# Experts for two sequences at once, one pool of eight PSUM banks, normalisation on VectorE, padded gates and a new order

## Chip, cores and metric

The kernel runs on all 8 cores of one Trainium2 chip. Each core works on its own four of the 32 sequences, with no traffic between cores. The metric is the device time in microseconds of the slowest core.

## The reference

```python
# x, ctx: (32, 128, 128); layer 0, then layer 1, each on the layernormed x with a residual
x = x + attention0(layernorm(x), ctx)     # 16 heads of 8, rotary, full softmax, output projection
x = x + experts(layernorm(x))             # 8 experts (128 -> 256 -> 128, relu), top 2 of a softmax gate
x = x + attention1(layernorm(x), ctx)     # 16 heads of 8, rotary, keys of the last 65 positions, biases
x = x + bitlinear_ffn(layernorm(x))       # 128 -> 512 -> 128, ternary weights, 8-bit tokens, gelu
```

This condenses the reference: its functions are `_L0_xattn_ref`, `_L0_ffn_ref`, `_L1_xattn_ref` and `_L1_ffn_ref`, with a layernorm ahead of each and the result added to x. All activations are f32. Every expert is computed for every token and weighted with its gate, which is zero for six of eight.

## The kernel before

The work of a core is 8 attention units u (layer u // 4, sequence u % 4), the experts of 4 sequences, and the last feed-forward of 4 sequences. The code is written for Bass by hand: one list of steps for each engine (at the end of each engine's block, such as `first_warm(9); project_k(0); turn_xn(0)`), and semaphores between them. `need` waits for a semaphore unless an earlier wait of the engine, or the table `COVERED`, makes it superfluous. An engine works strictly in the order of its list.

A unit goes as follows. `norm_stats`, `norm_moments` and `norm_eps` on DVE (L1033 to L1041), `norm_rstd` (a power) and `normalise` on POOL (L516, L521), `turn_xn` on PE (L656), a copy by ACT, `project_q` (L667), rotary by DVE and POOL. `scores(u, half)` (L701) makes the scores of two groups of four heads: each half is two matmuls over 32 rows of the array, half 0 on rows 0 to 63, half 1 on rows 64 to 127, with 512 columns each. `maxima(u, half)` on DVE (L1119) reads them. The maxima are turned (`turn_max`, L710) and `scores_turned(u, half)` (L728, L732) makes the transposed scores less the maximum, which `exps(u, half)` on ACT (L938) turns into weights. `weighted` (L746), `turn_o` (L756), `denominators` and `divide` on DVE, `turn_on` (L762), `project_out` (L770) and `residual` on DVE (L1161) end the unit. In layer 1 the masks are added by small matmuls into the same banks (L679).

Both kinds of scores live in two PSUM tiles of two banks each, A[0] for half 0 and A[1] for half 1. The other four banks are `general`, and the table `BANKS` lists each one's users in turn: each user waits until its predecessor has been read (`RELEASES`). `RINGS` does the same for A.

The experts run in groups. Here a group is one sequence: `moe_turn_x(g)` (L778), `moe_logits(g)` (L787), `moe_hidden(g, e, c)` (L798, one matmul of 128 columns for half c of expert e), `moe_relu` on ACT (L969), `moe_out(g, e)` (L819, two matmuls for a sequence), and `moe_add(g, e)` on DVE (L1214), which multiplies with the gate `comb[g]` and adds to X. `moe_top` and `moe_gate` on DVE make the gates. The gates are transposed beside expert 2 (L815) and multiplied with the biases b2 beside expert 5 (L817): gatesT and b2 have 8 rows.

The weights of the last feed-forward are made ternary on POOL (`ternary_round`, `ternary_low`, `ternary_high`, L566 to L575), for which DVE and PE give the scale (`weight_sums`, `weight_scales`). The feed-forward of sequence s is `ffn_normalise` (POOL, L521), `ffn_x_max`, `ffn_unit`, `ffn_inverse`, `ffn_round_x`, `ffn_quant_x` (DVE), `ffn_turn_x` (L826), `ffn_up` (L833), `ffn_hidden` (DVE), `ffn_gelu` (ACT), `ffn_h_max` (DVE), `ffn_round` (ACT), `ffn_quant_h` (DVE), `ffn_turn_h` (L839), `ffn_h_out` (ACT, L993), `ffn_down` (L847), `ffn_out` (DVE) and the store.

A matmul in f32 is two passes in the trace, so a row with x4 holds two of them.

Of the kernel before, what the change touches and what calls it, by code (L numbers as in the profile page):

```python
# [6 lines left out]
BF16 = mybir.dt.bfloat16  # L7
# [23 lines left out]
GROUPS = ((0, 1), (1, 1), (2, 1), (3, 1))  # L31
# [24 lines left out]
        "k_cosined": (1, 2), "loaded_early": (16,), "loaded_last": (16,), "q_cosined": (1, 2, 3, 4),  # L56
        "st_ps": (2, 4, 6, 8), "w_rounded": (2,), "xnT_ps": (1, 2, 3, 4, 5, 6), "xn_ready": (5, 6, 7, 8)
    },
    "PE": {
        "bias_summed": (1,), "consts_small": (4,), "exp_ready": (7, 8, 16), "f_hpre": (2, 3, 4), "f_out": (1, 2),  # L60
        "f_xq": (1,), "ktm_early": (4, 8, 12), "ktm_first": (1,), "ktm_ready": (1, 2, 3, 4), "m_comb": (1, 2, 3, 4),
        "m_h_sb": (3, 35, 53), "m_y_added": (12, 29, 31, 38, 39), "max_ready": (1, 11, 12), "ms_ready": (3, 4, 6),
        "nmT_sb": (3, 4, 6, 8), "oT_sb": (5,), "onT_sb": (1, 2, 6), "on_ready": (1, 5), "q_read": (2, 4, 6, 7, 8),
        "qtm_first": (1,), "qtm_ready": (1, 2, 3, 4, 5, 6), "sel_ready": (1,), "v_copied": (1, 2, 3, 5, 6, 7),
        "w_ternary": (2,), "wabs_ready": (2,), "x_done": (5, 7, 8), "xnT_sb": (3,), "xn_ready": (5,)
# [70 lines left out]
def build(nc, t, out):  # L136
    ctx = ExitStack()
    with ctx:
# [300 lines left out]
        def home(*user):  # L439
            return general[HOME[user]]  # L440

# [981 lines left out]
```

## Time and profile before

| | us |
|---|---|
| median of 3 runs | 129.28 |
| lowest, highest | 129.0, 129.98 |
| profiled execution, its own time | 128.91 |
| span of the slowest core in it (core 6) | 127.1 |
| spans of the 8 cores | 124.2 to 127.1 |

The span is from the first to the last instruction of a core; the profiled execution's own time has 1.8 us around it. The trace is of core 6. All times below count from the start of its span.

### The profile page before, as it was taken

To read this page: it belongs to the slowest core of one execution; us is meant where nothing else is said; L and a number is where in the kernel's file an instruction comes from. 1 tells how busy PE (TensorE), PEld (TensorE's weight loads), DVE (VectorE), ACT (ScalarE), POOL (GpSimd) and SP (SyncE) were. 2 spreads that over 40 slices of the span, in tenths; PEclk is the share of its full clock that TensorE was granted. 3 is DMA by queue.
4 is the path that set the end of the run, shared out by engine and by line. 5 is a ranking of instruction groups with operands and counts; after the bars stand their busy time and mean duration, and the time that the engine had idled before them with its cause. 6 is when DMAs were issued, how large, how long until landed. Compare 5 with 4: busy or idle time off the path is not lost.

```text
span 127.1 us, 2811 instructions; the slowest of 8 cores (124.2 to 127.1 us)
## 1 busy us (share of the span) xinstructions
PE 110.6 (87%) x1089; PEld 75.6 (59%) x1089; DVE 79.6 (63%) x296; ACT 62.6 (49%) x161; POOL 56.4 (44%) x90
## 2 busy tenths in 40 slices
PE   6679988999989999998999999999999899554371
PEld 2168633654457887896998877894655456211141
DVE  0137698559836576794644698672918546987952
ACT  4014664362266945566565334516071488434780
POOL 8946782605369000461040290019999255181000
PEclk9999999999999999999999999999999999965555
DMA  3999990000000000000000000000000000000001
GB/s 79 165 308 335 311 340 29 5 0 3 8 3 0 0 5 0 0 0 0 5 0 0 3 5 0 0 0 5 0 0 5 0 5 0 0 0 0 23 21 41
DMA packets 2045, 5.42 MB, mean 43 GB/s; under 512 B 232, under 2 KB 1264, under 8 KB 1776
## 3 DMA queue, kind: packets, MB, share of 16 engines
q1 hardware_dynamic: 1744, 4.72, 12.0%
q10 hardware_dynamic: 288, 0.53, 1.9%
q8 instruction: 8, 0.13, 0.4%
q14 instruction: 5, 0.04, 0.1%
HBM read 4.98 MB, written 0.26 MB: 41 GB/s over the span
## 4 chain that ended last, share of the span: by engine, by line
PE 65%; DVE 15%; POOL 6%; DMA 5%; ACT 3%; issue 2%; POOLq 1%; SPq 0%
PE bank L798 11%; PE bank L819 10%; PE A L732 8%; PE A L701 8%; DMA second<-in_second 5%; PE bank L746 5%; PE bank L623 4%; PE A L679 3%; PE A L728 3%; PE bank L667 3%; DVE nmax L1119 3%; POOL rstd L516 3%; DVE absmax L1283 2%; DVE hpre L1278 2%; PE bank L770 2%
## 5 line engine op out<-in xcount | busy, mean ns | idle before, releaser
L969 ACT ACTIVATE hid<-bank,third 128x128 f32<-128x128 f32 x64 | 20.6, 365 | 15.0 <-PE bank L798 9.7
L1119 DVE TENSOR_REDUCE nmax<-A 128x8 f32<-128x1024 f32 x16 | 19.1, 1217 | 6.5 <-PE A L701 6.4
L938 ACT ACTIVATE PT<-A 128x1024 f32<-128x1024 f32 x16 | 16.1, 1026 | 10.6 <-PE A L732 10.6
L798 PE MATMUL bank<-xgT,w 128*128 128x128 f32 x128 | 21.1, 289 | 0.2
L516 POOL TENSOR_TENSOR rstd<-var_eps,minus_half 128x1 f32<-128x1 f32 x16 | 9.1, 568 | 24.6 <-DVE var_eps L1041 24.5
L819 PE MATMUL bank<-w,hid 128*128 128x128 f32 x128 | 19.4, 280 | 0.0
L798 PEld LDWEIGHTS bank<-xgT,w 128*128 128x128 f32 x128 | 17.3, 191 | 2.6 <-issue 1.0
L1214 DVE SCALAR_TENSOR_TENSOR X<-bank,comb,X 128x128 f32<-128x128 f32 x32 | 11.1, 348 | 10.2 <-PE bank L819 9.3
L819 PEld LDWEIGHTS bank<-w,hid 128*128 128x128 f32 x128 | 16.5, 192 | 1.3 <-issue 0.8
L732 PE MATMUL A<-qTm,kT 32*128 32x512 f32 x64 | 14.3, 615 | 0.0
L701 PE MATMUL A<-kTm,qT 32*128 32x512 f32 x64 | 13.2, 627 | 0.6 <-POOL qT L543 0.6
L543 POOL TENSOR_TENSOR qT<-qcs 128x128 f32<-128x128 f32 x7 | 3.2, 453 | 18.7 <-DVE qcs L1049 14.9
L746 PE MATMUL bank<-PT,V 128*32 128x128 f32 x256 | 10.1, 278 | 0.0
L746 PEld LDWEIGHTS bank<-PT,V 128*32 128x32 f32 x256 | 6.1, 109 | 4.7 <-issue 3.5
L1033 DVE BATCH_NORM_STATS2 stats<-X 128x6 f32<-128x128 f32 x16 | 4.7, 292 | 5.4 <-DMA X<-in_x 5.1
L556 POOL TENSOR_TENSOR qTm<-qT,early 128x512 f32<-128x512 f32 x7 | 7.3, 1038 | 0.3
L521 POOL TENSOR_SCALAR xn<-X,moments,rstd 128x128 f32<-128x128 f32 x8 | 6.5, 813 | 0.3
L679 PE MATMUL A<-third,layer 32*128 32x128 bf16 x128 | 5.7, 216 | 0.8 <-ACT PT L938 0.7
L538 POOL TENSOR_TENSOR kT<-kcs 128x256 f32<-128x256 f32 (+1 forms) x4 | 3.4, 838 | 6.7 <-DVE kcs L1049 5.7
L728 PE MATMUL A<-nmT,sel 32*128 32x128 bf16 x128 | 6.0, 215 | 0.4 <-DVE nmax L1119 0.4
L944 ACT COPY oT<-bank 128x256 f32<-128x256 f32 x8 | 3.0, 371 | 6.3 <-PE bank L746 6.3
L701 PEld LDWEIGHTS A<-kTm,qT 32*128 32x128 f32 x64 | 4.2, 184 | 2.3 <-POOL qT L543 0.9
(129 smaller groups left out, 196.3 us busy)
## 6 DMA issues: line engine op xcount, KB each, us to landing
w<-in_w SPq DMA_DIRECT2D x2, 1024.0 KB, 10.4
last<-in_last SPq DMA_DIRECT2D x1, 896.0 KB, 15.6
layer<-in_layer SPq DMA_DIRECT2D x1, 644.0 KB, 13.6
early<-in_early ACTq DMA_DIRECT2D x1, 324.0 KB, 5.3
third<-in_third SPq DMA_DIRECT2D x1, 308.0 KB, 7.3
out_x<-yout SPq DMA_DIRECT2D x4, 64.0 KB, 1.6
early<-in_ctx_rest ACTq DMA_DIRECT2D x1, 192.0 KB, 7.0
second<-in_second SPq DMA_DIRECT2D x1, 192.0 KB, 6.9
```

What stands on the lines that cost most here:

```text
L516: pool.tensor_tensor(rstd[:, ln, s:s + 1], var_eps[:, ln, s:s + 1], minus_half[:, :], ALU.pow).then_inc(rstd_ready[ln], 1)
L679: pe.matmul(A[half][:, i, :, 32 * b:32 * b + 32], table[row(g), b, :], identb[row(g), row(g)].unsqueeze(1).broadcast_to([32, RM, 32]), sta ...
L701: mm = pe.matmul(A[half][:, i, :, :], qT[u][row(g), :], kTm[row(g), u, :, :], start=(L == 0), stop=True, skip_group_check=True)
L728: pe.matmul(A[half][:, i, m, :], sel[row(g), m, :], nmT[u][row(g), :], start=(L == 0 and m == 0), stop=False, skip_group_check=True)
L732: mm = pe.matmul(A[half][:, i, :, :], kT[row(g), u, :], qTm[u % QTM][row(g), :, :], start=False, stop=True, skip_group_check=True)
L746: mm = pe.matmul(home("o", u)[32 * m:32 * m + 32, (i == 3) * 128:(i == 3) * 128 + 128], V[:, at:at + 32], PT[u % 2][half][:, i % 2, m, :], ...
L798: pe.matmul(home("hid", g, e, c)[:, 0:n * 128], w1[:, e, c * 128:(c + 1) * 128], xgT[g][:, :, :], start=True, stop=True).then_inc(m_h_ps, 1)
L819: mm = pe.matmul(y, hid[(g * E + e) % HIDS][:, c, b, :], w2[:, e, c, :], start=(c == 0), stop=(c == NCH - 1), skip_group_check=True)
L938: act.activation(PT[u % 2][half][:, :, :, :], A[half][:, :, :, :], ACT.Exp, scale=SCALE).then_inc(exp_ready, 1)
L969: act.activation(hid[(g * E + e) % HIDS][:, c, 0:n, :], home("hid", g, e, c)[:, 0:n * 128].rearrange("p (b q) -> p b q", b=n), ACT.Relu, b ...
L1119: dve.tensor_reduce(nmax[u][:, 2 * half:2 * half + 2, :], A[half][:, :, :, :], AX.X, ALU.max, negate=True).then_inc(max_ready, 1)
L1214: dve.scalar_tensor_tensor(x, Y[:, b * 128:(b + 1) * 128], comb[g][:, b, e:e + 1], x, ALU.mult, ALU.add).then_inc(m_y_added, 1)
```

## The change

GROUPS becomes ((0, 2), (2, 1), (3, 1)): the experts of sequences 0 and 1 run together, with 256 columns in each matmul of `moe_hidden` and 256 in each `moe_relu`; `moe_out` and `moe_add` still have a matmul pair and an add for each sequence. All eight PSUM banks are one pool of four pairs; scores take any pair, other users any bank. `normalise`, `moe_normalise` and `ffn_normalise` go from POOL to DVE. b2 and gatesT get 128 rows, which POOL first sets to zero, and the load of b2 waits for that. The load of the rest of the context goes from ACT's queue to SP's, behind `second` and a wait for POOL's first large memset; there are 8 warm matmuls and not 9. The lists of all engines and the table of waits are new.

```diff
-GROUPS = ((0, 1), (1, 1), (2, 1), (3, 1))
+GROUPS = ((0, 2), (2, 1), (3, 1))
...
+        ("s", 0, 0), ("s", 1, 0), ("st", 0, 1), ("st", 1, 1), ("st", 2, 0), ("st", 3, 0), ("xg", 0),
...
-RINGS = [
...
-        b2 = sb("b2", [E, D])
+        b2 = sb("b2", [128, D])
...
-        gatesT = sb("gatesT", [E, G, 128])
+        gatesT = sb("gatesT", [128, G, 128])
...
-        A = [ps(f"A{h}", [128, 2, RM, 128]) for h in range(2)]
-        general = [ps(f"bank{i}", [128, 512]) for i in range(len(BANKS))]
+        pairs = [ps(f"pair{i}", [128, 2, 512]) for i in range(4)]
...
         def home(*user):
-            return general[HOME[user]]
+            return pairs[HOME[user] // 2][:, HOME[user] % 2, :]
+        def home_pair(*user):
+            return pairs[HOME[user] // 2][:, :, :].rearrange("p i (m k) -> p i m k", m=RM)
...
         def bank_free(eng, *user):
-            wait_free(eng, BANKS[HOME[user]], user)
+            for users in BANKS:
+                if user in users:
+                    wait_free(eng, users, user)
...
             sp.dma_start(second[:, :], t["second"]).then_inc(loaded_second, 16)
+            sp.wait_ge(split_zeroed, 1)
+            sp.dma_start(early[:, EARLY:], t["ctx_rest"]).then_inc(loaded_ctx_rest, 16)
...
-            sp.dma_start(b2[:, :], t["b2"]).then_inc(loaded_w2, 16)
+            sp.wait_ge(pads_zeroed, 2)
+            sp.dma_start(b2[0:E, :], t["b2"]).then_inc(loaded_w2, 16)
...
+            def pad_zero():
+                pool.memset(b2[:, :], 0.0).then_inc(pads_zeroed, 1)
+                pool.memset(gatesT[:, :, :], 0.0).then_inc(pads_zeroed, 1)
...
-                ring_free(pe, "s", u, half)
+                bank_free(pe, "s", u, half)
+                A = home_pair("s", u, half)
...
-                act.dma_start(early[:, EARLY:], t["ctx_rest"]).then_inc(loaded_ctx_rest, 16)
...
+            def normalised(dst, ln, s):
+                dve.wait_ge(rstd_ready[ln], s + 1)
+                return dve.tensor_scalar(dst, X[:, s, :], moments[:, ln, s, 0:1], rstd[:, ln, s:s + 1],
+                                          ALU.subtract, ALU.mult)
...
-                dve.tensor_reduce(nmax[u][:, 2 * half:2 * half + 2, :], A[half][:, :, :, :], AX.X, ALU.max, negate=True
+                dve.tensor_reduce(nmax[u][:, 2 * half:2 * half + 2, :], home_pair("s", u, half), AX.X, ALU.max, negate=True
...
-                        dve.tensor_copy(gatesT[:, b, :], beside[0:E, b, :]).then_inc(m_y_added, 1)
+                        dve.tensor_copy(gatesT[0:E, b, :], beside[0:E, b, :]).then_inc(m_y_added, 1)
```

The order, first on PE in layer 1, from the first half of unit 6's scores (qT6) to the first half of unit 5's turned scores (nmT5, qTm1). Rows of L679, or L673 after the change, are the masks. Before:

```order
L701 MATMUL A0<-kTm,qT6 128x512 x2
L679 MATMUL A1<-third,layer1 128x4x32 [waits exp_ready]
L679 MATMUL A1<-third,layer1 128x4x32 x7
L701 MATMUL A1<-kTm,qT6 128x512 x2
L656 MATMUL bank3<-second,xn1 128x128 [waits wstep,xn_ready]
L746 MATMUL bank1<-PT00,V 32x128 x8
L667 MATMUL bank3<-xnT1,layer1 128x128 [waits xnT_sb]
L667 MATMUL bank3<-xnT1,layer1 128x128
L679 MATMUL A0<-third,layer1 128x4x32 [waits max_ready]
L679 MATMUL A0<-third,layer1 128x4x32 x7
L728 MATMUL A0<-nmT5,sel 128x128 x8
L732 MATMUL A0<-qTm1,kT 128x512 x2
```

And after:

```order
L673 MATMUL pair1<-third,layer1 128x4x32 [waits q_ready]
L673 MATMUL pair1<-third,layer1 128x4x32 x7
L696 MATMUL pair1<-kTm,qT6 128x512 x2
L673 MATMUL pair3<-third,layer1 128x4x32 [waits exp_ready]
L673 MATMUL pair3<-third,layer1 128x4x32 x7
L696 MATMUL pair3<-kTm,qT6 128x512 x2
L673 MATMUL pair0<-third,layer1 128x4x32 [waits m_y_added,nmT_sb]
L673 MATMUL pair0<-third,layer1 128x4x32 x7
L724 MATMUL pair0<-nmT5,sel 128x128 x8
L728 MATMUL pair0<-qTm1,kT 128x512 x2
L673 MATMUL pair2<-third,layer1 128x4x32 x8
L724 MATMUL pair2<-nmT5,sel 128x128 x8
```

Before, half 0 is always in A0 and half 1 in A1, and each of the three halves shown waits for a reader. After, the four halves (two of scores, two of turned scores) are in four pairs, and the last one names no wait. The transposition of xn7, a half of weighted(4) and the projection of q7 stood between the two units and now come later.

Second, on PE at the program's end: the products of sequences 2 and 3 of the last feed-forward (hq0 and hqT0 belong to sequence 2, hq1 and hqT1 to sequence 3), before:

```order
L839 MATMUL bank1<-third,hq0 128x128 [waits f_hq]
L839 MATMUL bank1<-third,hq0 128x128 x3
L839 MATMUL bank2<-third,hq1 128x128 [waits f_hq]
L839 MATMUL bank2<-third,hq1 128x128 x3
L847 MATMUL bank1<-fw2q,hqT0 128x128 [waits f_hqT_sb]
L847 MATMUL bank1<-fw2q,hqT0 128x128 x3
L847 MATMUL bank3<-fw2q,hqT1 128x128 [waits f_hqT_sb]
L847 MATMUL bank3<-fw2q,hqT1 128x128 x3
```

And after:

```order
L835 MATMUL pair1<-third,hq0 128x128 [waits f_hq]
L835 MATMUL pair1<-third,hq0 128x128 x3
L843 MATMUL pair1<-fw2q,hqT0 128x128 [waits f_hqT_sb]
L843 MATMUL pair1<-fw2q,hqT0 128x128 x3
L835 MATMUL pair1<-third,hq1 128x128 [waits f_hq]
L835 MATMUL pair1<-third,hq1 128x128 x3
L843 MATMUL pair1<-fw2q,hqT1 128x128 [waits f_hqT_sb]
L843 MATMUL pair1<-fw2q,hqT1 128x128 x3
```

ffn_down(2) moved ahead of ffn_turn_h(3).

Third, on POOL between the layer-1 keys and the second normalisation (xg0 to xg2 are the normalised inputs of the experts), before:

```order
L549 TENSOR_TENSOR kTm<-kT,early 128x512 [waits k_ready4]
L549 TENSOR_TENSOR kTm<-kT,early 128x512
L516 TENSOR_TENSOR rstd<-var_eps,minus_half 128x1 [waits var_ready1]
L521 TENSOR_SCALAR xg1<-X,moments,rstd 128x128 [waits rstd_ready1]
L516 TENSOR_TENSOR rstd<-var_eps,minus_half 128x1 [waits var_ready1]
L521 TENSOR_SCALAR xg2<-X,moments,rstd 128x128 [waits rstd_ready1]
L516 TENSOR_TENSOR rstd<-var_eps,minus_half 128x1 [waits var_ready2]
L516 TENSOR_TENSOR rstd<-var_eps,minus_half 128x1 [waits var_ready1]
```

And after:

```order
L550 TENSOR_TENSOR kTm<-kT,early 128x512
L533 TENSOR_TENSOR rstd<-var_eps,minus_half 128x1 [waits var_ready1]
L567 TENSOR_SCALAR wtmp<-last,wrecip 128x512 [waits wscale_ready]
L533 TENSOR_TENSOR rstd<-var_eps,minus_half 128x1 [waits var_ready1]
L571 TENSOR_SCALAR last<-wtmp 128x512 [waits w_rounded]
L567 TENSOR_SCALAR wtmp<-last,wrecip 128x512
L576 TENSOR_SCALAR fw1q<-last 128x512 [waits w_clipped]
L571 TENSOR_SCALAR last<-wtmp 128x512 [waits w_rounded]
L533 TENSOR_TENSOR rstd<-var_eps,minus_half 128x1 [waits var_ready1]
L576 TENSOR_SCALAR fw2q<-last 128x512 [waits w_clipped]
```

The normalisations are gone from POOL's list, and the ternary operations (wtmp, last, fw1q, fw2q), which before stood between the units of layer 1, now stand among the three first rstd of the experts.

## Rows read from the trace of the kernel before

**Rows 1.** the page, busy us of each engine (share of the span) and its instructions

```profile
PE 110.6 (87%) x1089; PEld 75.6 (59%) x1089; DVE 79.6 (63%) x296; ACT 62.6 (49%) x161; POOL 56.4 (44%) x90
```

**Rows 2.** timeline of PE, layer 0's scores: start us, us, engine, line, what

```profile
13.62 1.14 PE L701 MATMUL A<-kTm,qT 32*128 32x512 f32 x8
...
14.69 0.71 PE L667 MATMUL bank<-xnT,second 128*128 128x128 f32 x4
...
16.94 1.78 PE L701 MATMUL A<-kTm,qT 32*128 32x512 f32 x8 [0.57 <-POOL qT L543]
...
18.66 0.71 PE L667 MATMUL bank<-xnT,second 128*128 128x128 f32 x4
...
33.14 0.40 PE L728 MATMUL A<-nmT,sel 32*128 32x128 bf16 x8
...
35.19 1.13 PE L623 MATMUL bank<-early,layer 128*128 128x256 f32 x4
...
39.67 0.42 PE L728 MATMUL A<-nmT,sel 32*128 32x128 bf16 x12
...
41.05 0.71 PE L819 MATMUL bank<-w,hid 128*128 128x128 f32 x4
```

**Rows 3.** timeline of PE, layer 1's scores; idle before and its releaser in brackets

```profile
72.81 0.42 PE L679 MATMUL A<-third,layer 32*128 32x128 bf16 x12
...
74.19 1.43 PE L798 MATMUL bank<-xgT,w 128*128 128x128 f32 x10
...
87.54 0.40 PE L679 MATMUL A<-third,layer 32*128 32x128 bf16 x8 [0.30 <-ACT PT L938]
...
89.78 0.33 PE L656 MATMUL bank<-second,xn 128*128 128x128 f32 x1
...
101.96 0.40 PE L679 MATMUL A<-third,layer 32*128 32x128 bf16 x8 [0.40 <-ACT PT L938]
...
104.42 0.65 PE L746 MATMUL bank<-PT,V 128*32 128x128 f32 x16
```

**Rows 4.** chain that ended last, at two experts: start us, us, what

```profile
48.57 0.41 PE bank L817 x2
...
48.98 0.66 PE bank L819 x4
...
61.86 0.45 PE bank L819 x4
```

**Rows 5.** groups by line and form: busy, mean ns | idle before, releaser

```profile
L1119 DVE TENSOR_REDUCE nmax<-A 128x8 f32<-128x1024 f32 x16 | 19.1, 1217 | 6.5 <-PE A L701 6.4
...
L1214 DVE SCALAR_TENSOR_TENSOR X<-bank,comb,X 128x128 f32<-128x128 f32 x32 | 11.1, 348 | 10.2 <-PE bank L819 9.3
...
L521 POOL TENSOR_SCALAR fxn<-X,moments,rstd 128x128 f32<-128x128 f32 x4 | 3.2, 795 | 0.4
...
L570 POOL TENSOR_SCALAR last<-wtmp 128x512 f32<-128x512 f32 x2 | 3.8, 1918 | 0.0
...
L993 ACT COPY hqT<-bank 128x512 bf16<-128x512 bf16 x4 | 2.3, 586 | 2.6 <-PE bank L839 2.6
...
L817 PEld LDWEIGHTS bank<-b,gatesT 8*128 8x128 f32 x8 | 1.2, 182 | 0.6 <-issue 0.2
...
L1264 DVE TENSOR_SCALAR fxr<-fxn,inverse 128x128 f32<-128x128 f32 x4 | 1.0, 281 | 0.0
```

**Rows 6.** timeline of DVE, one sequence's gates, first and last instruction

```profile
46.16 0.17 DVE L1169 TENSOR_TENSOR logit<-bank,third 128x8 f32<-128x8 f32 x1
...
48.19 0.17 DVE L1203 TENSOR_TENSOR comb<-pick 128x8 f32<-128x8 f32 x1
```

**Rows 7.** timeline of PE, first projection of V and last two products

```profile
11.81 1.77 PE L633 MATMUL bank<-third,early 128*128 128x256 f32 x4
...
123.28 0.61 PE L847 MATMUL bank<-fw2q,hqT 128*128 128x128 bf16 x4
...
124.15 0.61 PE L847 MATMUL bank<-fw2q,hqT 128*128 128x128 bf16 x4 [0.25 <-ACT hqT L993]
```

More of the change, by code:

```diff
@@ L132 @@
+    [
[3 rows of a table added]
+    ],
+    [
[3 rows of a table added]
     ],
@@ L672, in row, with put_mask @@
                 return slice(32 * g, 32 * g + 32)
-            def put_mask(table, half):
+            def put_mask(A, table, half):
                 for b in range(4):
@@ L678, in put_mask @@
                         g = 2 * half + i
-                        pe.matmul(A[half][:, i, :, 32 * b:32 * b + 32], table[row(g), b, :],
+                        pe.matmul(A[:, i, :, 32 * b:32 * b + 32], table[row(g), b, :],
                                   identb[row(g), row(g)].unsqueeze(1).broadcast_to([32, RM, 32]), start=(b == 0),
@@ L727, in scores_turned @@
                         g = 2 * half + i
-                        pe.matmul(A[half][:, i, m, :], sel[row(g), m, :], nmT[u][row(g), :],
+                        pe.matmul(A[:, i, m, :], sel[row(g), m, :], nmT[u][row(g), :],
                                   start=(L == 0 and m == 0), stop=False, skip_group_check=True)
@@ L731, in scores_turned @@
                     g = 2 * half + i
-                    mm = pe.matmul(A[half][:, i, :, :], kT[row(g), u, :], qTm[u % QTM][row(g), :, :], start=False,
+                    mm = pe.matmul(A[:, i, :, :], kT[row(g), u, :], qTm[u % QTM][row(g), :, :], start=False,
                                    stop=True, skip_group_check=True)
@@ L890, in _ @@
+            ffn_turn_x(2); ffn_turn_x(3); ffn_up(2); ffn_up(3); ffn_turn_h(1); ffn_down(1); ffn_turn_h(2)
+            ffn_down(2); ffn_turn_h(3); ffn_down(3)
         @block.scalar
@@ new lines, in _ @@
+            maxima(3, 0); maxima(3, 1); k_cos(4); k_sin(4); max_high(3); max_low(3); denominators(0); divide(0)
+            denominators(1); divide(1); residual(0); norm_stats(1, 0); bias_sum(); denominators(2)
+            weight_scale_out(); norm_moments(1, 0); divide(2); residual(1); norm_eps(1, 0); weight_scale_inverse()
+            norm_stats(1, 1); norm_moments(1, 1); norm_eps(1, 1); moe_normalise(0, 0); moe_normalise(0, 1)
+            moe_top(0); residual(2); denominators(3); norm_stats(1, 2); divide(3); norm_moments(1, 2); moe_gate(0)
```

379 lines of the change are left out of this document (178 added, 201 removed), and 6 rows, old and new, of the table BANKS.

## Prediction

> **What bounds the kernel now.** I read the page's busy table first: PE is busy for 110.6 us, 87% of the span, DVE for 79.6, and no other engine's executing part for more than 63% [rows 1]. So a change pays where it takes time out of PE's in-order stream or out of the chain behind the last attention unit. Grouping experts takes nothing from PE's columns (a 256-column matmul for two 128-column ones), and moving the normalisation to DVE moves work between engines that wait anyway. I therefore looked in PE's timeline for stretches in which the same instructions take unequal time. There are two kinds.
>
> First, attention scores. Each of the eight units computes its scores (L701) and its turned scores (L732) in two halves on different row groups of the array. Where both halves find their PSUM free they run side by side: both halves of unit 0 take 14.69 - 13.62 = 1.07 us, both turned halves of unit 3 take 41.05 - 39.67 = 1.38 [rows 2]. Where the second half waits for its one PSUM tile A1, which a reader (DVE's maximum or ACT's exponential) gives up only after A0, they run one after the other: unit 1 takes 18.66 - 16.94 = 1.72, unit 2's turned scores 35.19 - 33.14 = 2.05 [rows 2]. In layer 1, masks included, both halves of unit 4 take 74.19 - 72.81 = 1.38, of unit 6 89.78 - 87.54 = 2.24 and unit 7's turned scores 104.42 - 101.96 = 2.46, and two of these starts come after a wait for the exponential (0.30 and 0.40) [rows 3].
>
> Second, the bias of the experts. Its matmul has 8 rows, and its two passes advance the chain by 0.41 us, the four passes behind it by 0.66, where four passes of the same shape otherwise take 0.45 [rows 4].
>
> **The change part by part**, all against the profiled execution (span 127.1, time 128.91, which is 0.37 under the median of 129.28).
>
> *One pool of banks, layer 0.* Six score pairs (units 1 to 3, turned 0 to 2) run apart; the first is 1.72 and the last 2.05 [rows 2], together 12.0. Side by side they would be 3 x 1.07 + 3 x 1.38 = 7.4. Ceiling 4.6, floor 0, as DVE needs 1.22 for each maximum [rows 5] and could become the pace. The new order gives turned halves and scores of neighbouring units different pairs, so even halves of different operations overlap, but unit 2's halves are split by a projection. I take 2.9.
>
> *Both sequences of group 0.* The experts now start only when two sequences are normalised, and no expert's result can be added before the gates of both are known. Before, gates took from 46.16 (logits) to 48.36, 2.2 us, for one sequence [rows 6]; for two, with residual, denominators and statistics put between them, I take 4.5 (3.5 to 6), and then two adds of 0.35 [rows 5] before the first bank is free: 5.2 us. PE has in that time four experts' halves and two outputs, sixteen 128-column units at 0.45 / 2, 3.6 us. So PE stands about 1.6 there and perhaps 0.8 ahead of it waiting for the second sequence; the kernel before lost, by the same count, about 1.5 in the same stretch. Net loss 0.9, between 0 and 3. Afterwards an expert of two sequences gives PE 1.8 us of work for two wider ReLUs in place of four; ACT has more slack, and so has the wait for hid. PE's own gain is small. I take +0.6 (0 to 2).
>
> *Padded gates.* Four matmuls: 4 x (0.41 - 0.22 + 0.66 - 0.45) = 1.6; I take 1.5, between 0 and 1.6. The cost could be of the 8-row shape or of something that stays.
> The Trainium skill (TensorE: Matmul & The Clock Gate, "LDWEIGHTS (loading the stationary operand)") says that a weight load takes its time by columns and not by rows; the load here does so, 0.18 us for 8 rows [rows 5]. By that rule alone the padding would be worth nothing. The skill's TensorEngine Tiling ("Key Properties") says that a change of tiling mode drains the engine, which fits the 0.66 behind the 8-row matmul. I go by the stretch in the chain.
>
> *One pool, layer 1.* Four pairs (scores of units 6 and 7, turned 6 and 7) run apart, the first 2.24, the last 2.46 [rows 3]. Side by side: 1.38 for scores, and 1.38 + (1.38 - 1.07) = 1.69 for turned ones, an estimate from rows 2 and 3. That frees 3.0, and 0.7 of waits for the exponential go where another pair is free. Ceiling 3.7, floor 0. In the new order no first half of the five pairs behind unit 4's turned scores waits for a reader of scores, and the second halves of two do (the first piece of the order in the part on the change); I take 2.5.
>
> *Normalisation on DVE.* It costs DVE 16 x 0.28 = 4.5 us, from its nearest row (two operations over 128 x 128), and takes 16 x 0.80 from POOL [rows 5]. The hop saves 0.5, but rstd stays on POOL, and in the tail two normalisations now queue on DVE ahead of the two maxima that follow: 0 on the path (-0.5 to +0.8). It hides under PE, as DVE still stands a third of the span.
>
> *Start.* One warm matmul fewer, ctx_rest behind `second` on SP's queue, and the second projection of V ahead of the first scores. The four passes of the first V projection took 1.77 us [rows 7], so unit 0 starts up to 1.8 later, but the work is only moved: 0 (-0.8 to +0.5).
>
> *End.* Two things are worse. The new order puts ffn_down(2) ahead of ffn_turn_h(3). ffn_down(2) began at 123.28 for 0.61, and ffn_down(3) at 124.15 [rows 7]. Now ffn_turn_h(3) can begin only when ffn_down(2) has been fed, at 123.9, takes 0.5, its copy on ACT 0.59 [rows 5], and ffn_down(3) begins at 125.0: 0.85 lost with nothing to cover it. And the table load of Gelu now stands ahead of the last oT copies, with the copy of onT(6) behind Gelu: 0.25. Sum -1.1 (-2 to 0).
>
> Sum: 2.9 - 0.9 + 0.6 + 1.5 + 2.5 - 1.1 = 5.5 us. 128.91 - 5.5 = 123.4; at the median's level 123.8.
>
> **The rivals.**
> *The padding buys nothing*: the stretch of 0.41 + 0.66 stays because the transposes of the gates and the masks beside it still switch shapes. For it: the load itself is no longer than others. Against: the surplus stands at this matmul and the one behind it, and nowhere else in the experts' chain. 123.8 + 1.5 = 125.3. The Trainium skill's sentence on weight loads, quoted above by its section, would have it so.
> *The readers set the pace.* Eight PSUM banks free PE, but each score half needs 1.22 us of DVE [rows 5], and each turned half an exponential of ACT over as many elements. If PE, relieved of one wait, meets the next one at the same reader, both pool terms fall to a tenth and 128.91 - 0.5 + 0.9 - 0.6 - 1.5 + 1.1 = 128.3, at the median's level 128.7. Against: sixteen maxima are 19.1 us of DVE's 127.1 [rows 1, 5].
> *Slower: the doubled gate of group 0.* The place is between the last scores of layer 0 and the first add of group 0. POOL now does five of the six ternary operations (the two of L570 take 1.92 each [rows 5]; no more than 11.5 for all six, I take 8) ahead of the rstd of sequence 2, and DVE, which is strictly in order, has moe_normalise(1, 0) between moe_add(0, 1) and moe_add(0, 2). When POOL is late, every later add, every bank of the pool that holds an expert, and PE stand. By my walk POOL is free about 1 us before DVE asks. The mechanism decides when the first adds slip by more than 5.5 us against this walk, the whole of the gain. With POOL's ternary block, 8 us, in the open less that 1 us of lead: 123.8 + 7 = 130.8. Against: PE has 3.6 us of expert work that needs no add.
>
> **How the numbers follow.** The forecast (gains near the sum) 62%, the padding worthless 15%, the readers 12%, the gate 11%. What a measurement of this kernel tells from no change is about 1%, so faster means under 128.0: forecast, padding and a quarter of the readers' case, 0.80; within 1%: 0.09; slower, the gate and little else, 0.11. The likeliest time is 123.8. The ends: below, both pool terms at their ceilings are (4.6 - 2.9) + (3.7 - 2.5) = 2.9 more, with 0.4 from the waits for hid, so 120.5; above, the readers' case at 128.7. Beyond those lies about a fifth.
>
> **What would show it.** Right: both halves of most score pairs start within 0.3 us of each other; layer 0's scores end some 3 us earlier; the matmul of the bias advances PE by 0.22 a step; ffn_down(3) follows ffn_turn_h(3) by over a us; PE's longest stand is at the first outputs of group 0. Wrong: pairs still 2 us long with DVE or ACT named as the one waited for; DVE standing for rstd of sequence 2 while POOL does ternary work; ffn_down(3) following ffn_turn_h(3) as closely as before.

## The result

The changed kernel takes 122.34 us (median of 4, 121.2 to 122.84) against 129.43 for the kernel before in the same session: ratio 0.9416, 95% interval 0.9341 to 0.9492. The profiled execution has 121.94 us and a span of 120.2 (core 5), 6.9 less than before. The forecast was 123.8 with a range of 120.5 to 128.7. Here and below a ratio is formed from the undisturbed executions alone (in the others the cores of one die show a lower clock) and a median from all of them, so the two can differ by about 1%.

### The profile after

Busy times of the page, answering to [rows 1]. PE is busy for 8.8 us less, POOL for 12.8 less, DVE for 4.0 more.

```profile
PE 101.8 (85%) x1056; PEld 71.0 (59%) x1056; DVE 83.6 (70%) x303; ACT 58.5 (49%) x143; POOL 43.6 (36%) x76
```

Windows of the kernel before, cut at unit 0's first scores, the end of unit 3's turned scores, the start of unit 6's scores and the end of unit 7's weighted values (columns: stretch, its length, busy us of each engine with instructions, granted TensorE clock, share of the DMA engines, GB/s):

```profile
0.00:13.60 13.60, 10.78 (x31) 6.76 (x31) 5.06 (x18) 3.65 (x8) 9.94 (x28) 1.00 0.82 229
13.60:41.05 27.45, 26.19 (x277) 14.47 (x276) 19.41 (x55) 14.30 (x41) 15.07 (x21) 1.00 0.21 70
41.05:87.50 46.45, 45.02 (x422) 38.68 (x420) 30.28 (x131) 24.88 (x78) 12.29 (x19) 1.00 0.01 2
87.50:107.70 20.20, 19.28 (x317) 11.28 (x317) 11.30 (x38) 10.12 (x18) 15.03 (x19) 1.00 0.01 2
107.70:127.10 19.40, 9.31 (x51) 4.43 (x47) 13.54 (x60) 9.64 (x20) 4.09 (x7) 0.62 0.05 14
```

The same five of the changed kernel:

```profile
0.00:14.98 14.98, 10.99 (x35) 7.21 (x35) 6.96 (x22) 3.24 (x8) 8.26 (x28) 1.00 0.83 242
14.98:39.64 24.66, 23.18 (x267) 12.86 (x267) 20.44 (x53) 12.78 (x36) 11.72 (x16) 1.00 0.17 58
39.64:83.97 44.33, 42.84 (x396) 36.69 (x395) 30.22 (x128) 22.74 (x64) 16.86 (x21) 1.00 0.01 1
83.97:100.70 16.73, 16.23 (x317) 9.66 (x316) 11.61 (x39) 9.38 (x19) 4.50 (x8) 1.00 0.01 2
100.70:120.20 19.50, 8.54 (x52) 4.59 (x48) 14.33 (x65) 10.34 (x20) 2.24 (x4) 0.63 0.05 15
```

The stretches changed by -1.4, +2.8, +2.1, +3.5 and -0.1 us (gains positive). Two pieces of work crossed a cut: the second projection of V (some 1.0 us) went from the second stretch to the first, and 1.3 us of the experts' first work went from the second to the third, for 0.6 that came the other way, net 0.7. With equal work on both sides the gains are, as estimates from these rows, about -0.4, 1.1, 2.8, 3.5 and -0.1. They do not depend on the core: from unit 0's first scores to PE's end the eight cores take 111.1 to 111.2 us before and 102.8 to 103.3 after.

PE's timeline, answering to [rows 2, 3]: the two halves of unit 0's scores, unit 1's scores, unit 6's scores, the last turned ones.

```profile
14.98 1.13 PE L696 MATMUL pair<-kTm,qT 32*128 32x512 f32 x4
...
16.79 1.13 PE L696 MATMUL pair<-kTm,qT 32*128 32x512 f32 x4
...
18.48 1.37 PE L696 MATMUL pair<-kTm,qT 32*128 32x512 f32 x8
19.79 0.33 PE L650 MATMUL pair<-second,xn 128*128 128x128 f32 x1
...
83.97 0.40 PE L673 MATMUL pair<-third,layer 32*128 32x128 bf16 x10
...
85.22 0.40 PE L673 MATMUL pair<-third,layer 32*128 32x128 bf16 x8
...
95.68 0.39 PE L673 MATMUL pair<-third,layer 32*128 32x128 bf16 x8 [0.46 <-ACT nmT L924]
...
97.51 0.23 PE L822 MATMUL pair<-third,fxq 128*128 128x128 bf16 x1
```

Unit 1's scores (both halves from 18.48 on, side by side in two pairs) take 1.31 for 1.72, unit 6's with masks 1.25 for 2.24, unit 7's turned ones 1.83 for 2.46. The exponentials no longer release a half of scores or turned scores, as they did at 87.54 and 101.96 before. Unit 0 got worse: its halves, side by side in 1.07 us before, now start 1.81 us apart with a projection and a transposition between them, and each takes PE 1.05 us by itself. The reader of scores is no slower: its group has the 1217 ns of [rows 5], and stands only 1.9 us where it stood 6.5.

```profile
L1123 DVE TENSOR_REDUCE nmax<-pair 128x8 f32<-128x1024 f32 x16 | 19.2, 1217 | 1.9 <-PE pair L696 1.7
```

PE around the bias matmul of the experts, answering to [rows 4]: it advances PE by 0.23 (0.41 before), and the four passes behind it by 0.44 (0.66 in the chain of rows 4, 0.55 in the timeline of the kernel before).

```profile
66.39 0.27 PE L774 MATMUL pair<-second,xg 128*128 128x128 f32 x1
66.50 0.39 PE L813 MATMUL pair<-b,gatesT 128*128 128x128 f32 x2
66.73 0.61 PE L815 MATMUL pair<-w,hid 128*128 128x128 f32 x4
67.17 0.39 PE L794 MATMUL pair<-xgT,w 128*128 128x128 f32 x2
```

DVE at the gates of two sequences and the first adds [rows 6]: 4.0 us from 43.05 to the first add, where I took 4.5.

```profile
43.05 0.17 DVE L1173 TENSOR_TENSOR logit<-pair,third 128x16 f32<-128x16 f32 x1 [1.65 <-PE pair L783]
...
47.05 1.13 DVE L1218 SCALAR_TENSOR_TENSOR X<-pair,comb,X 128x128 f32<-128x128 f32 x4
```

PE at the end [rows 7]: ffn_down(3) follows ffn_turn_h(2) by 3.00 us and not by 2.15.

```profile
114.19 0.61 PE L835 MATMUL pair<-third,hq 128*128 128x128 bf16 x4 [0.56 <-DVE hq L1295]
...
115.88 0.63 PE L835 MATMUL pair<-third,hq 128*128 128x128 bf16 x4
117.19 0.61 PE L843 MATMUL pair<-fw2q,hqT 128*128 128x128 bf16 x4 [0.68 <-ACT hqT L984]
```

### The profile page after: what moved, and what is told of

It reads as the page before. It is cut to its first block, busy times and chain, and to the rows that moved or that the text cites. A ratio compares the mean times of both kernels' runs of the same rounds, so it can differ in the third digit from the quotient of the medians.

```text
span 120.2 us, 2717 instructions; the slowest of 8 cores (116.9 to 120.2 us)
## 1 busy us (share of the span) xinstructions
PE 101.8 (85%) x1056; PEld 71.0 (59%) x1056; DVE 83.6 (70%) x303; ACT 58.5 (49%) x143; POOL 43.6 (36%) x76
## 3 DMA queue, kind: packets, MB, share of 16 engines
q1 hardware_dynamic: 1888, 4.91, 13.3%
## 4 chain that ended last, share of the span: by engine, by line
PE 66%; DVE 16%; ACT 7%; DMA 4%; POOL 2%; issue 1%; POOLq 1%
PE pair L794 11%; PE pair L815 11%; PE pair L696 8%; PE pair L728 5%; PE pair L742 5%; PE pair L617 5%; PE pair L661 4%; DMA early<-in_early 4%; ACT PT L929 3%; PE pair L673 3%; PE pair L724 2%; PE pair L627 2%; DVE absmax L1289 2%; POOL rstd L533 2%; PE pair L650 1%
## 5 line engine op out<-in xcount | busy, mean ns | idle before, releaser
L960 ACT ACTIVATE hid<-pair,third 128x128 f32<-128x128 f32 (+1 forms) x48 | 17.4, 401 | 15.4 <-PE pair L794 9.0
L929 ACT ACTIVATE PT<-pair 128x1024 f32<-128x1024 f32 x16 | 15.8, 1029 | 11.9 <-PE pair L728 8.1
L1123 DVE TENSOR_REDUCE nmax<-pair 128x8 f32<-128x1024 f32 x16 | 19.2, 1217 | 1.9 <-PE pair L696 1.7
L794 PE MATMUL pair<-xgT,w 128*128 128x128 f32 (+1 forms) x96 | 17.8, 316 | 0.7 <-DVE X L1218 0.7
L815 PE MATMUL pair<-w,hid 128*128 128x128 f32 x128 | 17.9, 278 | 0.0
L1218 DVE SCALAR_TENSOR_TENSOR X<-pair,comb,X 128x128 f32<-128x128 f32 x32 | 10.2, 346 | 10.5 <-PE pair L815 9.9
L815 PEld LDWEIGHTS pair<-w,hid 128*128 128x128 f32 x128 | 16.1, 192 | 0.2
L794 PEld LDWEIGHTS pair<-xgT,w 128*128 128x128 f32 x96 | 14.3, 191 | 2.0 <-DVE X L1218 1.0
L696 PE MATMUL pair<-kTm,qT 32*128 32x512 f32 x64 | 13.8, 624 | 0.0
L728 PE MATMUL pair<-qTm,kT 32*128 32x512 f32 x64 | 11.6, 615 | 0.0
L544 POOL TENSOR_TENSOR qT<-qcs 128x128 f32<-128x128 f32 x7 | 3.2, 455 | 13.9 <-DVE qcs L1053 10.7
L673 PE MATMUL pair<-third,layer 32*128 32x128 bf16 x128 | 5.5, 217 | 0.5 <-ACT nmT L924 0.5
```

The costliest lines, as they stand in the source:

```text
L673: pe.matmul(A[:, i, :, 32 * b:32 * b + 32], table[row(g), b, :], identb[row(g), row(g)].unsqueeze(1).broadcast_to([32, RM, 32]), start=(b ...
L696: mm = pe.matmul(A[:, i, :, :], qT[u][row(g), :], kTm[row(g), u, :, :], start=(L == 0), stop=True, skip_group_check=True)
L728: mm = pe.matmul(A[:, i, :, :], kT[row(g), u, :], qTm[u % QTM][row(g), :, :], start=False, stop=True, skip_group_check=True)
L794: pe.matmul(home("hid", g, e, c)[:, 0:n * 128], w1[:, e, c * 128:(c + 1) * 128], xgT[g][:, :, :], start=True, stop=True).then_inc(m_h_ps, 1)
L815: mm = pe.matmul(y, hid[(g * E + e) % HIDS][:, c, b, :], w2[:, e, c, :], start=(c == 0), stop=(c == NCH - 1), skip_group_check=True)
L929: act.activation(PT[u % 2][half][:, :, :, :], home_pair("st", u, half), ACT.Exp, scale=SCALE).then_inc(exp_ready, 1)
```

## The experiments

Each ratio is to the kernel before, run on the same chip in the same session. Where two variants differ by under 1%, I compare stretches of their traces from unit 0's first scores on, since the landing of the first loads shifts everything ahead of that by up to 2 us from core to core.

### Padded gates, in both kernels

```diff
# kernel before; POOL's memsets of the two tiles and the waits for them come with it
-        b2 = sb("b2", [E, D])
+        b2 = sb("b2", [128, D])
-        gatesT = sb("gatesT", [E, G, 128])
+        gatesT = sb("gatesT", [128, G, 128])
...
# changed kernel, the reverse
-  pe.matmul(Y[:, beside], gatesT[:, b, :], b2[:, :], start=True, ...
+  pe.matmul(Y[:, beside], gatesT[0:E, b, :], b2[0:E, :], start=True, ...
```

> The kernel before with the padded gates alone: b2 and gatesT with 128 rows, zeroed by POOL behind its first normalisation, everything else as before. My theory (the 8-row matmul costs 0.19 us at itself and 0.21 at the matmul behind it, in four places): the step of the bias matmul falls from 0.41 to 0.22 us and the one behind it from 0.66 to 0.45, and the time falls by 1.5 us, ratio to before 0.988. Rival (a weight load costs by columns and not by rows, so the padding is worth nothing): both steps stay, ratio 1.000. Third possibility: the steps shrink but the experts then wait for DVE's adds or ACT's ReLUs, ratio 0.994 to 1.000 with more idle time before L814 to L824.

Measured: 127.33 against 128.78 us, ratio 0.9889 (0.9820 to 0.9958).

> The changed kernel with the bias matmul over rows 0 to 7 again (gatesT[0:E], b2[0:E]); the zeroing and the wait for it stay. My theory: the step goes from 0.23 back to about 0.41 us and the one behind it from 0.44 to 0.66, four times, so 1.5 us are lost: about 1.2 points of the ratio to before above the changed kernel's 0.942, so 0.954. In group 0 the experts wait for the first adds anyway, so part of two of the four may be hidden: not under 0.8 us. Rival: nothing, 0.942.

Measured: 123.8 us, ratio 0.9639 (0.9584 to 0.9694), 1.0 point above what I expected. PE around the matmul in this one:

```profile
66.72 0.27 PE L774 MATMUL pair<-second,xg 128*128 128x128 f32 x1
66.93 0.48 PE L813 MATMUL pair<-b,gatesT 8*128 8x128 f32 x2
67.34 0.71 PE L815 MATMUL pair<-w,hid 128*128 128x128 f32 x4
67.89 0.39 PE L794 MATMUL pair<-xgT,w 128*128 128x128 f32 x2
```

Against the same rows of the changed kernel above, the 8-row matmul starts 0.21 us behind the transposition ahead of it and not 0.11, advances PE by 0.41 and not 0.23, and the four passes behind it take 0.55 and not 0.44: 0.39 us for each of four places. The prediction had the sum (0.40) but not the part ahead of the matmul. The padding is worth what I priced (1.5); the rival that gave it nothing falls. That the ratio says more is not the padding: from unit 0's first scores to PE's end core 0 of the two traces takes 104.38 and 102.84 us, 1.5 more, while the core whose trace the page shows (2) has some 0.3 more in layer 0 and 0.3 in the last stage, where nothing was edited; the medians of the eight cores differ by 1.9. The rest of the ratio's 2.2 points stays open.

### The end, in the old order

```diff
-            ffn_down(2); ffn_turn_h(3); ffn_down(3)
+            ffn_turn_h(3); ffn_down(2); ffn_down(3)
```

> The changed kernel with ffn_turn_h(3) ahead of ffn_down(2) again, in PE's list alone. My theory: ffn_down(3) starts about 0.87 us behind ffn_down(2), as in the kernel before (124.15 against 123.28), and not 3.00 behind the first turn of sequence 2 less what that took; the time falls by 0.85 us, 0.7 points under the changed kernel's 0.942, so 0.935. Rival: hq of sequence 3 comes so late that PE only waits in another place, no change, 0.942.

Measured: 120.86 us, ratio 0.9407 (0.9361 to 0.9454). The ratio can't tell it from 0.942, and 0.935 lies just outside its interval; the trace can tell:

```profile
113.97 0.61 PE L835 MATMUL pair<-third,hq 128*128 128x128 bf16 x4 [0.57 <-DVE hq L1295]
...
116.12 0.61 PE L843 MATMUL pair<-fw2q,hqT 128*128 128x128 bf16 x4 [0.25 <-ACT hqT L984]
```

From the turn of sequence 2's h to ffn_down(3), 116.12 - 113.97 = 2.15 again, 0.85 less than 3.00. On all eight cores the three stages up to the first ffn_turn_x are as long as in the changed kernel, within the 0.4 us by which cores differ.

### One pair for each half, with the new order

The changed kernel with `COVERED` emptied is the control, since the table was not made for other banks.

> Control for the three that are sent with it: the changed kernel with the table COVERED emptied, so that every wait that an earlier one makes superfluous is issued again (the three move banks or steps, for which the table was not made). Nothing else differs. Expected: the changed kernel's ratio of 0.942, within 0.005; a wait on a semaphore that has long been reached should cost next to nothing. If each cost 50 ns in PE's stream, the some 100 superfluous ones of PE would add 5 us: ratio 0.98.

Measured: 122.43 us, ratio 0.9547 (0.9427 to 0.9668), higher than expected, with an interval that begins where the expectation lies. From unit 0's first scores to PE's end it took 103.5 us, the changed kernel in its own control run 102.9: the superfluous waits cost at most some 0.7 us.

```diff
# banks 4 to 7; in layer 1 the halves have the other pair
-        ("s", 0, 0), ("s", 1, 0), ("st", 0, 1), ("st", 1, 1), ("st", 2, 0), ("st", 3, 0), ...
+        ("s", 0, 0), ("s", 1, 0), ("st", 0, 0), ("s", 2, 0), ("st", 1, 0), ("s", 3, 0), ("st", 2, 0), ("st", 3, 0), ...
```

> The control with scores and turned scores confined to one pair of banks for each half, as in the kernel before (half 0 of layer 0 in pair 2, half 1 in pair 3, in layer 1 the other way round); every other bank assignment, the order and the rest stay. My theory (side by side needs free pairs): second halves wait for the reader of the first pair's last user again, units take 1.7 to 2.4 us where they take 1.2 to 1.8; layer 0 from unit 0's first scores to the end of unit 3's turned ones gets 1.5 us longer, the stretch from unit 6's scores to the end of unit 7's weighted values 3 us longer; time 4 to 5 us over the control, ratio 0.975 to 0.98. Rival (the new order made the gain, not the number of pairs, or DVE and ACT as readers set the pace either way): within 1 us of the control, 0.942 to 0.950, and the stretches as long as the control's.

Measured: 133.32 us in the median, with no ratio, since some cores lost clock in each of its seven executions (see the last section). Cores that kept theirs have spans of 123.4 to 125.9, against 118.4 to 120.5 in the control. On such a core (3), from unit 1's first scores to unit 3's turned ones, and from unit 6's scores to the step behind unit 7's turned ones:

```profile
14.49 1.84 PE L854 MATMUL pair<-kTm,qT 32*128 32x512 f32 x8
...
24.71 0.40 PE L882 MATMUL pair<-nmT,sel 32*128 32x128 bf16 x8 [0.75 <-DVE nmax L1281]
...
27.15 1.13 PE L854 MATMUL pair<-kTm,qT 32*128 32x512 f32 x4 [0.85 <-ACT PT L1087]
...
37.71 0.65 PE L886 MATMUL pair<-qTm,kT 32*128 32x512 f32 x2
...
83.63 1.09 PE L854 MATMUL pair<-kTm,qT 32*128 32x512 f32 x4
...
100.39 0.23 PE L980 MATMUL pair<-third,fxq 128*128 128x128 bf16 x1
```

And the control, core 0:

```profile
16.53 1.39 PE L665 MATMUL pair<-kTm,qT 32*128 32x512 f32 x8
...
36.95 0.65 PE L697 MATMUL pair<-qTm,kT 32*128 32x512 f32 x2
...
82.61 0.65 PE L665 MATMUL pair<-kTm,qT 32*128 32x512 f32 x2
...
95.94 0.23 PE L791 MATMUL pair<-third,fxq 128*128 128x128 bf16 x1
```

23.22 against 20.42 us, and 16.76 against 13.33: the free choice of a pair is worth 2.8 us in layer 0 (I expected 1.5) and 3.4 in layer 1. The other cores that kept their clock (0, 1 and 7) have the same two lengths within 0.03 us. The rival (the readers set the pace either way) falls; they bound PE only where a pair is fixed, and there they are named, nmax and PT.

### Normalisation, in both kernels

```diff
# changed kernel: POOL's list, and none on DVE
-            norm_rstd(1, 0); ternary_round(0); norm_rstd(1, 1); ternary_low(0); ...
+            norm_rstd(1, 0); moe_normalise(0, 0); ternary_round(0); norm_rstd(1, 1); moe_normalise(0, 1); ...
```

> The control with all 16 normalisations on POOL again, each right behind its rstd, and none on DVE. My forecast priced the move at 0 (0.5 us either way); the traces now suggest two effects: in the last stage the stretch from the last output projection to the turn of sequence 2's h was 0.8 us shorter after the change, and at the start DVE's normalisation of sequence 0 was stretched to 1.35 us. Theory: the last stage loses 0.8 to 1.3 us (a POOL pass of 0.80 for one of 0.34, and a hop, twice in a row for the last two sequences), the start gains 0.3, the experts' first input comes 0.5 later behind POOL's ternary work: ratio 0.952. Rival: everything of it is hidden, 0.942, and the 0.8 us of the last stage come from the order.

Measured: 126.36 us, ratio 0.9884 (0.9774 to 0.9995), 0.034 over its control, where I expected 0.010. Part of that is clock: six of the eight cores in the profile lost it from about 40 to 48 us, behind a stand of 1.19 us for POOL's xg. PE's waits on a core that kept its clock there (7): total us, times, longest.

```profile
PE pair L799 <- DVE fxq L1237: 2.7, 2, 2.4
...
PE pair L751 <- POOL xg L507: 1.8, 2, 1.2
```

It also waits 1.0 in all for POOL's xn. The control (core 0) has 0.9 for fxq, nothing for xg or for POOL's xn, and 1.2 for DVE's xn at the start. From unit 0's first scores to the end this core took 106.8 against 103.5, so the move is worth some 3.3 us here: 2.4 of it ahead of the last stage, 0.9 in it.

> The kernel before with all 16 normalisations on DVE, each a few steps behind its variance in DVE's list, POOL's other steps as before, COVERED emptied. The reverse edit on the changed kernel (all on POOL) cost 3.3 us between undisturbed cores, where I had put the move at 0. Theory A (the move itself is worth it: 0.80 us on POOL against 0.34 on DVE and one hop less, at each of the 16): ratio 0.975 to 0.985, most of it at the waits for POOL's xg and in the last stage. Theory B (it is worth it only in the changed kernel, whose order has ternary work of POOL between the rstd of the experts, and whose experts wait for two sequences): the kernel before has POOL idle there, so 0.5 us either way, ratio 0.995 to 1.004.

Measured: 128.94 against 129.33 us in the medians of all executions, ratio 1.0067 (1.0004 to 1.0131): no gain in the time. Inside the cores there is one. The span of the slowest core is 126.5 us in the median, 127.5 in the kernel before; from unit 0's first scores to PE's end the eight cores take 110.3 to 110.7 us, before 111.1 to 111.2. It gains some 0.6 us in the last stage and 0.6 in the experts' stretch, and loses 0.3 to 0.7 in layer 0. In this variant alone the time is 1.9 to 3.0 us longer than the span of its slowest core, where every other kernel here has 1.7 to 1.9. What lies in that difference no trace shows, so the cause stays open. Theory A falls (it wanted 2 to 3 us); theory B holds in that the move gains far less here, 0.7 us within the cores against 3.3, but not in that it gains nothing.

### POOL's ternary block later

```diff
-            norm_rstd(1, 0); ternary_round(0); norm_rstd(1, 1); ternary_low(0); ternary_round(1); ternary_high(0)
-            ternary_low(1); norm_rstd(1, 2); ternary_high(1); norm_rstd(2, 0); ...
+            norm_rstd(1, 0); norm_rstd(1, 1); norm_rstd(1, 2); ternary_round(0); ternary_low(0); ternary_round(1)
+            ternary_high(0); ternary_low(1); ternary_high(1); norm_rstd(2, 0); ...
```

> The control with POOL's six ternary operations behind the rstd of sequences 1 and 2 of the experts instead of between them; POOL stands idle from 49.2 to 62.5 us in the changed kernel, so they have room. Theory (POOL's large operations hold up DVE's normalisations and casts at 39.6 to 46.7: 0.73, 0.63, 0.59 and 0.93 us where they take 0.34, 0.34, 0.15 and 0.65 alone, and the second rstd comes 0.5 later behind the first of them): the gates of group 0 are ready 0.8 us earlier, PE's stand of 0.65 us ahead of the hidden units of expert 2 goes and the first hidden unit starts 0.5 earlier: time 0.6 us less (0.3 to 1.0), ratio 0.937. Rival: PE is held by the exponential of unit 3 (0.73 us) and by its own work there, no change, 0.942; and the operations, now later, stretch the adds of DVE instead.

Measured: 121.37 us, ratio 0.9514 (0.9412 to 0.9617), not to be told from its control by the ratio. In the trace the first input of the experts is turned 8.64 us ahead of the second, in the control 9.21: 0.57 of the 0.65 that PE stood for DVE's adds are gone. The later stretches are equal.

### POOL's memsets at the start

```diff
-            norm_rstd(0, 0); v_zero(1, 0); v_zero(1, 1); v_zero(1, 2); v_zero(1, 3); v_ones(); ...
+            v_zero(1, 0); v_zero(1, 1); v_zero(1, 2); v_zero(1, 3); norm_rstd(0, 0); v_ones(); ...
```

> The changed kernel with all eight memsets of V ahead of the first rstd on POOL (four stand behind it now, beside DVE's normalisation of sequence 0, which took 1.35 us where its kin take 0.28 to 0.34). My theory (a DVE operation is held up while POOL works on SBUF): the normalisation of sequence 0 takes about 0.35 us and starts later by no more than the 0.3 to 0.6 us by which POOL's memsets outlast the load of X; unit 0's first turn on PE starts 0.5 us earlier (8.3 instead of 8.8), and the time falls by 0.3 to 0.7, ratio 0.937 to 0.940. Rival (the 1.35 us belong to the operation's form, or to the transfers that land at that time): it stays over 1 us long and the start is later by what POOL's four memsets take, 1 us or more: ratio 0.948.

Measured: 121.14 us, ratio 0.9431 (0.9376 to 0.9486). The normalisation did fall to 0.34 us, but the time from the landing of X to the first turn stayed at 3.39 us (3.43 in the changed kernel): the rstd waited for the memsets instead. So my theory was right about the normalisation and wrong about the start. The ratio can't decide on the time, as its interval holds both 0.940 and 0.948.

### Three edits together, beside a control

> The changed kernel itself, unaltered, as the control on this chip for the two that are sent with it: ratio 0.942 (0.934 to 0.949), stretches within 0.3 us of those of its first trace from unit 0's first scores on.

Measured: 121.95 us, ratio 0.9449 (0.9400 to 0.9498). Unit 0's first scores came at 14.56.

```diff
# with the end and the ternary block as above, on POOL:
-            norm_rstd(0, 0); v_zero(1, 0); ...
+            norm_rstd(0, 0); hold(); v_zero(1, 0); ...
+            def hold():
+                pool.wait_ge(xn_ready, 1)
```

> The changed kernel with three edits: ffn_turn_h(3) ahead of ffn_down(2) (worth 0.85 us in its own run), the six ternary operations of POOL behind the rstd of sequence 2's experts (0.57 us shorter between the first and the second input of the experts in its own run), and POOL held, behind the first rstd, until DVE's normalisation of sequence 0 is done, so that no POOL memset runs beside it. Theory of the shared access of DVE and POOL: that normalisation takes 0.34 us and not 1.35, and the time from the landing of X to the first turn falls from 3.4 us to 2.4. Sum 1.4 us, and up to 0.9 more if nothing else (the landing of the context and of V's weights) holds unit 0's first scores: ratio 0.942 less 0.011 to 0.018, about 0.928. Rival: the normalisation takes over 1 us although POOL stands (then it is the transfers that land then), and only 1.4 us are gained; or the later memsets of V hold up the first copies of V, and the start loses what it gained.

Measured: 120.24 us, ratio 0.9306 (0.9265 to 0.9347). It beats the changed kernel by 1.7 us and the kernel before by 9. Its start, on DVE and PE:

```profile
5.93 0.34 DVE L1037 TENSOR_SCALAR xn<-X,moments,rstd 128x128 f32<-128x128 f32 x1
6.42 0.30 PE L653 MATMUL pair<-second,xn 128*128 128x128 f32 x1 [0.86 <-DVE xn L1037]
8.30 1.22 PE L620 MATMUL pair<-early 128*128 128x128 f32 x4 [1.59 <-DMA early<-in_ctx_rest]
14.80 1.13 PE L699 MATMUL pair<-kTm,qT 32*128 32x512 f32 x4
```

The first turn comes 2.2 us behind the landing of X (4.26) and not 3.4, and on this core nothing is gained: PE then stands 1.59 us for the rest of the context, and the scores start at 14.80 (14.56 in the control). The medians of the eight cores are 12.6 and 12.9, within what landings do. From there to PE's end it took 101.56 us, the control 102.85: the 0.85 of the end and some 0.5 of the ternary block are the whole gain.

### Width of the experts' matmuls

```diff
-                pe.matmul(home("hid", g, e, c)[:, 0:n * 128], w1[...], xgT[g][:, :, :], start=True, stop=True)
+                for b in range(n):
+                    mm = pe.matmul(home("hid", g, e, c)[:, b * 128:(b + 1) * 128], w1[...], xgT[g][:, b, :], ...)
# and the ReLU likewise, one instruction for each sequence
```

> The changed kernel with each hidden matmul of group 0 made as two of 128 columns, and each of its ReLUs as two of 128 columns; gates, adds, waits, banks and order stay. It asks where the gain of grouping comes from, which I had put at -0.9 + 0.6 = -0.3 us and which the milestones now put at +1.3. Theory A (width does it: fewer instructions, each with its own start): PE needs more time for 32 narrow matmuls than for 16 wide ones, ACT 32 x 0.28 instead of 16 x 0.36, and the time rises by 0.5 to 1.3 us, ratio 0.946 to 0.952. Theory B (the width is worth nothing to PE, and the gain is that of the order, with more matmuls between a hidden half and the output that waits for its ReLU): PE's advance stays at 0.45 for 256 columns of two passes, time within 0.4 us, ratio 0.942 to 0.945.

Measured: 122.69 us, ratio 0.9513 (0.9465 to 0.9560), 0.0064 over the control sent with it, 0.8 us, though the intervals overlap; from unit 0's first scores to PE's end the medians of the eight cores are 103.7 and 103.1. PE needs little more for narrow matmuls (from 47.12 to 49.00 for four experts' halves of two sequences, 1.88; the wide ones, from 47.72 to 49.55, 1.83). From the second to the third input of the experts it took 16.2 us against 15.7. So width gives some 0.6 us (0.5 to 0.8) of what grouping gave, most of it not in PE's own time. What it is in was not separated.

## Why the prediction was right, and where it was not

The time came out 1.5 us under the forecast and inside the range; the likeliest case happened. Not all of its signs did. The bias matmul advances PE by 0.23, and ffn_down(3) follows ffn_turn_h(3) by 1.31 us, as said. But layer 0's scores end 1.4 us earlier and not 3, the halves of unit 0 and of unit 2 start 1.8 and 2.1 us apart, and PE's longest stand is not at the first outputs of group 0 (0.65) but at the first normalised input (1.87). By its own steps:

- *Pool, layer 1* (2.5, ceiling 3.7): right in mechanism, low in size. The stretch gained 3.5, and fixing the pairs costs 3.4. The four pairs of the term take 6.3 us for 9.2. I had kept back a part for second halves that wait; in the trace none of them waits.
- *Pool, layer 0* (2.9): the pool is worth 2.8 within the new order, and the six pairs of the term, 12.0 us before, take 9.1 in the changed kernel (summed from PE's rows; some halves of different operations mix there): 2.9 less, as priced. Yet the stretch gained only some 1.1. Of the missing 1.8, 1.0 is unit 0: its halves were side by side before, so the term left them out, and the new order parts them. The other 0.8 was not traced. The term priced banks and forgot that the order in which they serve had changed.
- *Both sequences of group 0* (-0.9 + 0.6): the step that failed by sign. The experts' stretch gained 2.8, of which 1.5 is the padding; 1.3 remain where -0.3 was forecast. The walk put PE's stands at 2.4 us; they were 0.73, for unit 3's exponential, and 0.65, at the adds. Width is some 0.6 of the rest, and the pool some 0.3: with pairs fixed, the stretch from unit 3's turned scores to unit 6's scores is 44.70 us on core 3, in the control 44.44 on core 0. What remains, about 0.4, was not separated.
- *Padded gates* (1.5): right, 1.4 in the kernel before and 1.5 in the changed one, between like cores. A tenth of a us at each place lies ahead of the matmul, where the prediction had none.
- *Normalisation on DVE* (0): near enough for the kernel before (no gain in the time, 0.7 us within the cores), wrong for the changed kernel, where taking it back costs 3.3 us. By PE's waits POOL's list, which has the ternary work between the experts' rstd, then brings xg late, and in the last stage the input of sequences 2 and 3 comes late. DVE's own cost was 0.34 us each and not 0.28. It is part of why group 0 and the end did better than their terms.
- *Start* (0): -0.4 on the two cores shown. Over all eight the first scores come at 12.1 in the median before (10.7 to 13.6) and at 13.0 after (11.2 to 15.0), which is the 1.0 us of V's projection that moved ahead of them; so the term of 0 was right. Two errors hid each other: DVE's normalisation was stretched to 1.35 us, which I had not seen coming, and did not matter, as the rest of the context lands next.
- *End* (-1.1): the 0.85 from the order of two steps was right to the hundredth. The sum was not, -0.1, because the stretch ahead of it, from the last output projections to ffn_turn_h(2), became 0.9 shorter (10.12 for 10.99). Normalisation on DVE is part of that: on POOL the same stretch takes 11.42, in its control 10.48, and on DVE in the kernel before 10.58. The 0.25 for the table load and the copies behind it was not measured by itself.
- *The rival of the doubled gate*: POOL's third rstd waited for DVE and not for the ternary block (it began at 47.10, DVE's variance ending at 47.02), so the case did not arise. Its smaller form did: the block stretched DVE's own instructions and held the adds by 0.6.

So the sum was near (5.5 for 6.9) partly by luck: errors of -1.8, +1.6, +1.0, +1.0 and -0.4 offset one another.

## What to carry to other kernels

Where the same matmuls take unequal time, ask which bank the second one waits for; a pool of pairs in place of one pair for each half was worth 6.2 us of 120 here, inside the new order. Price a move of work between engines against the order that comes with it, not against the old one: the same 16 normalisations were worth 0.7 us within the cores in one order and 3.3 us in the other. For the same reason parts taken back one at a time don't add up to the change: pool, normalisation, padding and width cost 6.2 + 3.3 + 1.5 + 0.6 = 11.6 us when each is taken out of the finished kernel, and all of the change gained 6.9. Look at pairs that were side by side too, as a new order can part them. An edit that removes a stall at the start is worth only the distance to the next landing, here next to nothing.

## What the hardware did unexpectedly

POOL holds up some of DVE's instructions. Beside POOL's memsets and ternary operations DVE's normalisation took 1.35, 0.73 and 0.63 us; with POOL standing or done it takes 0.34, and with the ternary block moved away the two of the experts take 0.35. The CAST of the experts' indices took 0.59 beside the block and 0.14 without. The changed kernel, POOL and DVE at its start and beside the ternary block:

```profile
6.66 1.92 POOL L519 MEMSET V<- 128x512 f32 x4
7.31 1.35 DVE L1034 TENSOR_SCALAR xn<-X,moments,rstd 128x128 f32<-128x128 f32 x1
8.81 0.45 PE L650 MATMUL pair<-second,xn 128*128 128x128 f32 x1 [1.87 <-DVE xn L1034]
...
40.71 1.93 POOL L571 TENSOR_SCALAR last<-wtmp 128x512 f32<-128x512 f32 x1
40.77 0.63 DVE L1034 TENSOR_SCALAR xg<-X,moments,rstd 128x128 f32<-128x128 f32 x1 [0.47 <-POOL rstd L533]
```

The first instruction ends at 8.66, with the last of the four memsets (8.58), not with the one during which it began. On the other cores the same normalisation took 0.61 to 1.35 us, and on core 0 it ended at 7.46 while the memsets ran to 7.91; how long DVE waits depends on where it arrives among them. The Trainium skill (SBUF — State Buffer, "SBUF: two separate sides") says that DVE in certain modes and POOL take a shared pair of ports as an exclusive lock for a whole instruction; the trace agrees that DVE can wait for POOL, but not in the length. At the memsets DVE lost more than one instruction of POOL, and at 40.77 it lost only some 0.3 us and was done at 41.40, 1.24 us before the POOL instruction beside it (POOL's times are rough in the profile, but all eight cores show this). That page bears on every move between these two engines, and I had not weighed it.

The clock can fall in the middle of a kernel. With fixed pairs PE stood 0.37, 0.75 and 0.85 us on core 3 in layer 0, and 0.58, 0.75 and 0.85 on core 4; core 3 kept its clock, core 4 ran at half of it (1.2 GHz in place of 2.4) for some 6 us and lost 3 (columns as in the windows above):

```profile
28.00:30.00 2.00, 1.58 (x16) 0.76 (x16) 1.93 (x4) 0.95 (x2) 1.66 (x2) 1.00 0.00 0
30.00:32.00 2.00, 1.41 (x4) 0.50 (x4) 2.00 (x3) 0.54 (x1) 0.00 (x0) 0.60 0.00 0
32.00:34.00 2.00, 2.00 (x6) 1.20 (x5) 1.23 (x2) 0.27 (x1) 0.00 (x0) 0.50 0.00 0
```

On that core it happened again at 95 to 99 us. So a kernel that stands more can lose more than its stands: the median rose by 10.9 us where cores that kept their clock lost 6.7 from unit 0's first scores on. In this execution the cores divide by the first of the three stands: those with 0.36 to 0.47 us (0, 1, 3 and 7) kept their clock in layer 0, those with 0.58 or 0.59 (2, 4, 5 and 6) lost it. The latter also started their scores later, at 14.2 to 15.2 us for 10.8 to 13.3, and no run separates the two.
